# Writing the expert slots' software pipeline out in straight code instead of a loop

**Profiler page.** How to read it: one execution, slowest core, us unless ns; L and a number is a source line. 1 busy time by engine, 2 the same in 40 slices (tenths; PEclk the granted TensorE clock), 3 DMA queues, 4 the chain that set the end, 5 groups by cost and what they waited for, 6 DMA issues and landing times.

```text
span 837.3 us, 26846 instructions
## 1 busy us (share of the span) xinstructions
PE 759.6 (91%) x8148; PEld 697.3 (83%) x8149; DVE 718.5 (86%) x2548; ACT 647.8 (77%) x1424; POOL 587.9 (70%) x660
## 2 busy tenths in 40 slices
PE   3689999999679899999999999699999999999992
PEld 3679999999558798888887788589989899898992
DVE  5889999999868978879799888799888898888881
ACT  1768999999776676777766775589989899898991
POOL 2749999999600452765765777777777777777774
PEclk9799999999889999999999999799999999999997
DMA  8997988886221441333332235333333323333210
GB/s 344 420 361 272 324 311 321 317 313 250 83 70 39 139 115 51 116 100 97 113 92 73 81 94 131 89 107 105 85 93 92 91 75 89 89 89 86 71 46 4
DMA packets 71659, 122.21 MB, mean 146 GB/s; under 512 B 11890, under 2 KB 59467, under 8 KB 68744
## 3 DMA queue, kind: packets, MB, share of 16 engines
q1 hardware_dynamic: 59144, 98.09, 35.2%
q0 software_dynamic: 12416, 22.87, 8.4%
HBM read 85.86 MB, written 36.12 MB: 146 GB/s over the span
## 4 chain that ended last, share of the span: by engine, by line
PE 46%; DVE 16%; issue 5%; POOL 4%; ACT 1%; DVEq 0%; POOLq 0%; ACTq 0%
POOL out L1712 4%; PE bank L1859 4%; PE bank L1880 4%; PE bank L1861 4%; PE bank L1879 4%; PE bank L1860 4%; PE bank L1881 4%; DVE attn_payload L1100 3%; PE bank L1371 3%; PE bank L1374 2%; PE bank L1847 2%; PE bank L1396 2%; DVE attn_qk_lo L1038 2%; DVE attn_bn_stats L1111 1%; PE bank L1383 1%
## 5 line engine op out<-in xcount | busy, mean ns | idle before, releaser
L936 POOL DMA_INDIRECT rows_by_expert<-attn_payload,attn_row_index x171 | 184.3, 1078 | 145.3 <-DVE attn_row_index L1243 95.6
L1712 POOL DMA_INDIRECT out<-hnT x184 | 215.5, 1171 | 56.1 <-issue 46.3
L1743 ACT ACTIVATE hnT<-bank,b_sb 128x256 f32<-128x256 f32 x368 | 144.2, 483 | 1.0 <-DVE hnT L1795 0.6
L693 PE MATMUL bank<-tok_scaled_weights,tok_x_row 128*128 128x128 f32 x1192 | 140.6, 275 | 0.3 <-ACT tok_scaled_weights L363 0.3
L693 PEld LDWEIGHTS bank<-tok_scaled_weights,tok_x_row 128*128 128x128 f32 x1192 | 138.9, 192 | 1.7 <-DVE tok_scaled_weights L607 0.6
L1795 DVE TENSOR_TENSOR hnT<-hnT 128x1024 f16<-128x1024 f32 x92 | 112.7, 1224 | 19.4 <-ACT hnT L1752 16.7
L1879 PE MATMUL bank<-w_hi,hnT 128*128 x736 | 129.2, 219 | 0.0
L1881 PE MATMUL bank<-w_hi,hnT 128*128 x736 | 128.9, 219 | 0.0
L1880 PE MATMUL bank<-w_lo,hnT 128*128 x736 | 128.8, 219 | 0.0
L451 POOL TENSOR_SCALAR tok_scaled_weights<-tok_w,tok_gamma 128x128 f32<-128x128 f32 x169 | 114.8, 691 | 13.4 <-PE bank L678 9.5
L363 ACT ACTIVATE tok_scaled_weights<-tok_w,tok_gamma 128x128 f32<-128x128 f32 x358 | 113.5, 395 | 2.9 <-PE bank L693 2.8
(11 more groups left out here) (236 smaller groups left out, 2185.1 us busy)
## 6 DMA issues: line engine op xcount, KB each, us to landing
tok_x_row<-x_tiles SPq DMA_DIRECT2D x11, 3328.0 KB, 12.3
hnT<-rows_by_expert SPq DMA_DIRECT2D x92, 132.0 KB, 2.2
h_rows<-tok_h_row SPq DMA_DIRECT2D x13, 832.0 KB, 12.5
hnT<-x_img SPq DMA_DIRECT2D x7, 1352.0 KB, 17.1
attn_h_in<-h_rows SPq DMA_DIRECT2D x42, 192.0 KB
attn_w_ffn_f<-w SPq DMA_DIRECT2D x8, 512.0 KB, 4.7
tok_x_row<-x_tiles SPq DMA_DIRECT2D x2, 1536.0 KB, 31.4
out<-hnT POOLq DMA_INDIRECT x184
```

Of the source, the lines that this page charges most:

```text
L693: last = nc.tensor.matmul(o, tile(t, k), wg[:, t % 4, k, :], start=False, stop=k == TILES_IN - 1 and i == n - 1)
L936: nc.gpsimd.indirect_dma_start(out=kept.by_expert[:, :], out_offset=bass.IndirectOffsetOnAxis(ap=idx[0:rows, b % 4, TILES * j + k:TILES * ...
L1712: nc.gpsimd.indirect_dma_start(out=self.out[:, :], out_offset=bass.IndirectOffsetOnAxis(ap=pay[:, j % SLOT_UNROLL, k, D + 3:D + 4].bitcast ...
L1743: last = nc.scalar.activation(g[:, j % 2, c, :], up_ps[j % 2][c // 2][:, c % 2 * SLOT:(c % 2 + 1) * SLOT], ACT.Gelu, bias=kept.b1[:, bass. ...
```

**Timings so far.**

- median of 3 runs: 839.35 us (837.48 to 841.55)
- profiled execution: 839.65 us, span 837.3 us, mean granted TensorE clock 0.973
- PE busy: 759.6 us, 91%
- VectorE (DVE) busy: 718.5 us, 86%
- ScalarE (ACT) busy: 647.8 us, 77%
- GpSimd (POOL) busy: 587.9 us, 70%
- GpSimd store, L1712: 184 times, 1171 ns mean, 215.5 us
- TensorE down matmuls, L1879, L1880, L1881: 736 times each, 219 ns mean
- TensorE up matmuls, L1859, L1860, L1861: 368 times each, 275 ns mean

**Computes.**

```python
logits = xt @ Ws + bs
probs = jax.nn.softmax(logits, axis=-1)
prob_max = jnp.max(probs, axis=-1)
routes = jnp.argmax(probs, axis=-1)            # one of 8 experts per token
def expert_ffn(w1, bb1, w2, bb2):              # 128 -> 512 -> 128
    h = jax.nn.gelu(xt @ w1 + bb1, approximate=False)
    return h @ w2 + bb2
out = jnp.einsum('te,etd->td', onehot, y) * prob_max[:, None]
h = h + out                                     # xt is the layer norm of h
```

**Patch.** The loop is replaced by straight code for all steps on the four compute engines. SyncE's loop that issues the loads stays. On TensorE the packed words are now loaded every 8 slots for the whole stage, where the loop loaded two words per round.

```diff
-    def rest(self, eng, step, first, round_begins=lambda i: None):
-        for n in range(first, self.PEEL):
-            self.peeled(step, n)
-        loops = (SLOTS - self.PEEL) // SLOT_UNROLL
-        with eng.Fori(0, loops) as i:
-            round_begins(i)
-            for j in range(self.PEEL, self.PEEL + SLOT_UNROLL):
-                step(i, j, lambda lag: True)
-        for n in range(self.PEEL + SLOT_UNROLL * loops, SLOTS + self.LAST):
-            step(loops, n - SLOT_UNROLL * loops, lambda lag, n=n: n - lag < SLOTS)
+    def rest_unrolled(self, step, first):
+        for n in range(first, SLOTS + self.LAST):
+            step(0, n, lambda lag, n=n: lag <= n < SLOTS + lag)
...
# scalar, vector and tensor; GpSimd with its store step from 0
-                experts.rest(act, experts_step, STEPS - EXPERTS_AT)
+                experts.rest_unrolled(experts_step, STEPS - EXPERTS_AT)
...
-        self.rest(pool, lambda i, j, live: live(4) and store(i, j - 4), 0)
+        self.rest_unrolled(lambda i, j, live: live(4) and store(i, j - 4), 0)
...
-            for half in range(2):
-                words[half] = load_word(SLOT_UNROLL * i + self.PEEL - self.LAST + 8 * half - EARLY_SLOTS, RUN)
...
+        def load_word(s):
+            if s < EARLY_SLOTS:
+                if s == 0:
+                    pe.wait_ge(plan.s_early_words, 1)
+                at, digits = WORDS + s, SHORT
+            else:
+                if s == EARLY_SLOTS:
+                    pe.wait_ge(plan.s_words, 1)
+                s = min(s, SLOTS - RUN)
+                at, digits = s - EARLY_SLOTS, RUN
+            words[s] = pe.value_load(table[0:1, 2, bass.ds(at, 1)], min_val=0, max_val=EXPERTS ** digits - 1)
+
+        def expert_of(s):
+            first = max(at for at in words if at <= s)
+            return (words[first] >> 3 * (s - first)) & (EXPERTS - 1)
...
             if live(2):
-                up(i, j - 2, expert_of(i, j - 2))
+                if (j - 2) % SHORT == 0:
+                    load_word(j - 2)
+                up(i, j - 2, expert_of(j - 2))
```

More of the change, by code:

```diff
@@ L1296, in _ @@
                         experts.peeled(experts_step, n - EXPERTS_AT)
-                experts.rest(dve, experts_step, STEPS - EXPERTS_AT)
+                experts.rest_unrolled(experts_step, STEPS - EXPERTS_AT)
             @block.tensor
@@ L1413, in ranks @@
                     last.then_inc(s_rk, 1)
-                experts_step, load_words = experts.tensor(pe, s_rk_read)
+                experts_step = experts.tensor(pe, s_rk_read)
                 queries_keys(0)
@@ L1441, in _ @@
                         experts.peeled(experts_step, n - EXPERTS_AT)
-                experts.rest(pe, experts_step, STEPS - EXPERTS_AT, load_words)
+                experts.rest_unrolled(experts_step, STEPS - EXPERTS_AT)
 class Plan:
@@ L1619 @@
     LAST = 4
-    PEEL = 28
     COUNT, JUMPS, COLUMNS, ROW, WORDS_AT = 6, 7, 8, 9, 10
@@ L1811, in step @@
         def step(i, j, live):
-            peeled = isinstance(i, int) and i == 0
             if live(0):
@@ L1816, in step @@
                 low(i, j - 1)
-            if peeled and j == self.COUNT:
+            if j == self.COUNT:
                 plan.count(dve, last_run)
-            if peeled and j == self.JUMPS:
+            if j == self.JUMPS:
                 plan.jumps(dve)
-            if peeled and j == self.COLUMNS:
+            if j == self.COLUMNS:
                 plan.later_columns(dve)
@@ L1824, in step @@
                 gelu_low(i, j - 3)
-            if peeled and j == self.ROW:
+            if j == self.ROW:
                 plan.later_table(dve)
@@ L1828, in step @@
                 finish(i, j - 4)
-            if peeled and j == self.WORDS_AT:
+            if j == self.WORDS_AT:
                 plan.words(dve)
@@ L1882, in down @@
             last.then_inc(s_down, 1)
[L1884 to L1889, removed]
-            for half in range(2):
-                words[half] = load_word(SLOT_UNROLL * i + self.PEEL - self.LAST + 8 * half - EARLY_SLOTS, RUN)
-        def load_straight(s):
-            if s in (0, SHORT):
+        words = {}
+        def load_word(s):
+            if s < EARLY_SLOTS:
@@ L1897, in load_straight @@
                 if s == 0:
                     pe.wait_ge(plan.s_early_words, 1)
-                straight[s] = load_word(WORDS + s, SHORT)
-            elif s in (EARLY_SLOTS, EARLY_SLOTS + 8, SLOTS - RUN):
+                at, digits = WORDS + s, SHORT
+            else:
                 if s == EARLY_SLOTS:
                     pe.wait_ge(plan.s_words, 1)
[L1903 to L1913, removed]
+                s = min(s, SLOTS - RUN)
+                at, digits = s - EARLY_SLOTS, RUN
@@ L1915, in step @@
+            words[s] = pe.value_load(table[0:1, 2, bass.ds(at, 1)], min_val=0, max_val=EXPERTS ** digits - 1)
+        def expert_of(s):
+            first = max(at for at in words if at <= s)
+            return (words[first] >> 3 * (s - first)) & (EXPERTS - 1)
         def step(i, j, live):
-            peeled = isinstance(i, int) and i == 0
             if live(1):
-                if peeled and j == self.ROW + 1:
+                if j == self.ROW + 1:
                     pe.wait_ge(plan.s_later, 1)
@@ L1920, in step @@
                 transposes(i, j - 1)
-            if isinstance(i, int):
-                s = SLOT_UNROLL * i + j
-                load_straight(s - 2 if s < SLOTS else SLOTS - RUN if s == SLOTS else None)
             if live(2):
-                up(i, j - 2, expert_of(i, j - 2))
-            if peeled and j == self.ROW:
+                if (j - 2) % SHORT == 0:
+                    load_word(j - 2)
+                up(i, j - 2, expert_of(j - 2))
+            if j == self.ROW:
                 plan.later_row_of_columns(pe)
@@ L1928, in step @@
             if live(4):
-                down(i, j - 4, expert_of(i, j - 4))
-        return step, load_words
+                down(i, j - 4, expert_of(j - 4))
+        return step
 def build(nc, out, **a):
```

**Outcome.** About level: a run takes 0.18% less time than it did.

The straight kernel takes 838.23 us (median of 20 runs), the looped one 839.75 us (20 runs). The ratio is 0.9982, 95% interval 0.9974 to 0.9989, so 1.5 us are gained (0.9 to 2.2 us).

The account below looks back on a forecast made before the run. GpSimd's stores, held to VectorE's pace, were taken to set the end. VectorE ending 5.9 us earlier, less four queued stores of 1.27 us, gains 0.8 us: 838.4 us forecast, range 834.0 to 842.0 us.

Parts of the forecast that it names:

- the four round starts: From expert step 28 on: loop round starts cost TensorE and the engines behind it 5.9 us, which straight code removes.
- the queue of 8 and then 4 stores: GpSimd's indirect stores: never short of work, their queue behind VectorE falls from 8 at 606 us to 4 at 810 us.
- it would not catch up: GpSimd's tail: four more stores remain queued at VectorE's end, 1.27 us each, leaving 0.8 us of 5.9 us gained.
- while VectorE is busy: GpSimd's stores: every second one takes 1.39 us then, against 0.97 us once VectorE stops, holding GpSimd to 2.99 us a slot.
- 1.497 us a store: GpSimd's pace from about 605 to 808 us, said to run right across the round starts, which only shortened its queue.
- The slower way: Fetching some 48 slots of extra straight code stalls engines a few tenths of a microsecond per slot: about 845 us; chance 0.10.

**Why the prediction was right, and what it left coarse.**

The main cause of the outcome: GpSimd's indirect stores set the end of this kernel, and they were locked to VectorE's pace with a queue of stores outstanding. The straight code let VectorE, which works on what TensorE and ScalarE hand it, finish 5.9 us earlier, and GpSimd then had four more stores to work off alone, 5.07 us. What is left, 0.8 us, reaches the end. With half the stores left out, so that GpSimd waits for VectorE, the same change was worth 6.5 us (836.58 against 830.07 us). With all stores kept and the lock broken by a shorter subtraction on VectorE, it was worth 7.3 us (836.85 against 829.55 us). In the real kernel it is worth 1.5 us.

- **What the loop cost.** The prediction took 5.9 us for the four round starts, from VectorE's 3.08 us and GpSimd's 2.99 us a slot. VectorE's last two additions began at 822.31 us before and at 816.43 us after, 5.9 us. The loading of the packed words (the expert numbers of the slots) in straight code showed no gap at 611 to 618 us.
- **That GpSimd sets the end.** Predicted from the queue of 8 and then 4 stores that it never emptied. Shown by leaving out every second store: the straight kernel fell from 838.23 to 830.07 us and its last store then waited for VectorE's addition. The looped kernel fell by 3.2 us, less than the 4.8 us expected, and its last store waited likewise.
- **That it would not catch up.** Predicted, and this carried the forecast: 5.9 us less four stores of 1.27 us, 0.8 us. The last store began 0.8 us earlier. The profiled executions, counted from the first store to the last (270.3 and 269.2 us), give 1.1 us, and the medians 1.5 us (0.9 to 2.2). The gain was undersized because the sum let only the stores after VectorE's end run free. Of the last 14 stores, from 810 us on, three were still lengthened before (1.41, 1.32 and 1.30 us) and none after (0.97 us each). That is 1.1 us, the whole difference of GpSimd's stores (215.5 and 214.4 us). The time forecast was 838.4 us, measured 838.23 us; that they lie so close is partly luck. The forecast started from the median of three runs, 839.35 us, where twenty gave 839.75 us, the measured gain was nearly twice the 0.8 us, and 839.35 less 0.8 is 838.55 and not 838.4.
- **Why it would not catch up.** Here the prediction was coarse: it said that a store is long "while VectorE is busy". What holds it is one operation, the 1.23 us subtraction with both inputs in SBUF. Of the straight kernel's 184 stores 84 begin in it, and they end 0.84 us after it (the few that begin at its very end take their own 0.97 us); one that begins during the other operations takes 0.97 to 1.00 us. The Trainium skill, in "SBUF — State Buffer", section "Who interferes with whom", says that a VectorE instruction with two SBUF inputs contends with a GpSimd instruction that reads SBUF; the trace agrees, if the store counts as one that reads SBUF (it takes its row numbers from there), and the hold measured here lasts until the subtraction has ended.
- **Why the pace was the same to the hundredth.** The held store fixes the phase of the following ones, so the next subtraction catches one again if it is longer than about 0.58 us, an estimate from the steady period and the stores' durations. With the subtraction cut to 0.69 us the lock held (836.14 us, stores of 1158 ns mean), with it cut to 0.42 us the lock broke (829.55 us, 978 ns). The prediction took the unchanged 1.497 us a store across the round starts as GpSimd's steady pace. It comes of three stores fitting into a step of 4.45 us there, in place of two into 2.99 us. So each stand of TensorE let GpSimd shorten its queue, which is why the round starts cost almost nothing at the end.
- **The slower way.** Fetching the extra code was the rival for a slower kernel. Instruction bytes rose from 1.25 to 1.66 MB, and the steady steps stayed at 2.99 us but for one of 3.32 us. GpSimd put back in its loop alone gave 838.02 us, the same as the straight kernel. The price named for this rival did not fit its condition: a few tenths of a microsecond on each of 48 slots are 10 us or more, and 845 us would need only 0.12 us a slot.

**What to carry to other kernels.**

Before you remove stalls of the engine that looks busiest, count how far the last engine of the pipeline is behind at several times. A queue that shrinks at every stall and is constant between them says that the stalls are being hidden, and their removal will show mostly as a longer tail. And when two engines with different work show the same period to the hundredth of a microsecond, look for a lock between them: here shortening an operation of VectorE, not of GpSimd, was worth 8.7 us (838.23 to 829.55 us, with three quarters of the low parts left out). Of these, some 2.8 us were VectorE's own shorter work in the first and last steps, and the rest came from GpSimd's queue, but only once the operation was shorter than the gap that the lock leaves.

**What the runs showed of the hardware that was not expected.**

- An indirect store of GpSimd, 0.97 us by itself and 1.27 us from start to start, that begins inside a VectorE subtraction of two SBUF tensors does not end before 0.84 us after it. The longest one recorded was 2.05 us, in the straight kernel with every second store left out, begun just as a subtraction of 1.20 us began (1.20 + 0.84 = 2.04). A store begun 0.6 us before the subtraction takes 0.99 us.
- Between the three lengths tried, the effect of the subtraction's length is a step and not a slope. From 1.23 us to 0.69 us the stores' mean went from 1165 to 1158 ns; from 0.69 to 0.42 us it went to 978 ns.
- A round start of the hardware loop costs more than the 0.8 to 1.2 us that the chain calls issue: VectorE's additions around one of them stand 4.45 us apart (614.52 and 618.97 us) where 2.99 us is the rule, 1.46 us more, and around the other three 4.61 to 4.84 us. GpSimd's own loop, put back alone, costs nothing that can be seen.
